# Five of eight query chunks rotated before the first page merge, value pages read back on ScalarE's queue, old pages fetched between layer-0 weights

## The edit

Five query chunks, in place of two, are rotated ahead of the first merge; the sixth stands between the key and the value merges, and two follow. The six fetches of old pages stand between the layer-0 weight blocks 5, 6 and 7 in place of between the first two chunks of scatters. The three value read-backs and the three value stores are issued from ScalarE's queue; the key ones stay on the sync engine's. The first gather of key pages is issued after the first two query scalings and masks, not before them.

```diff
+        Q_FIRST = 5
+        pages = new_rows.rearrange("(j b o) c -> j b o c", j=WR, b=B)
+        def read_back(j, kv):
+            part = slice(TOK * kv, TOK * (kv + 1))
+            return MERGE[j].rearrange("p (o c) -> p o c", o=BLOCK)[:, :, part], pages[j][:, :, part]
...
             sp.wait_ge(rows_out, 16 * NT)
-            for kv in range(2):
-                for j in ORDER:
-                    sp.dma_start(MERGE[j]..., pages[j]...).then_inc(rows_back[kv][j], 16)
-            for i, (kv, j) in enumerate(LAYS):
+            for j in ORDER:
+                sp.dma_start(*read_back(j, 0)).then_inc(rows_back[0][j], 16)
+            for i, j in enumerate(ORDER):
                 sp.wait_ge(laid, i + 1)
-                sp.dma_start(upd[kv][P * j:P * (j + 1), :], BASE[j][kv]).then_inc((upd_k_stored, upd_v_stored)[kv][j], 16)
+                sp.dma_start(upd[0][P * j:P * (j + 1), :], BASE[j][0]).then_inc(upd_k_stored[j], 16)
...
                 w_diag(q)
+                if q == 5:
+                    pool.wait_ge(lhs_set, 1)
+                    pool.wait_ge(kept_w, 4)
+                    pool.wait_ge(tables_k, 4)
+                    pool.wait_ge(tables_q, 4)
+                    pool.wait_ge(lhs_tok_set, 1)
+                    get_base(ORDER[0])
+                if q == 6:
+                    get_base(ORDER[1])
+                    get_base(ORDER[2])
             pool.wait_ge(row_set, 1)
             pool.wait_ge(rows_filled, 16)
-            put_rows(0)
-            pool.wait_ge(lhs_set, 1)
-            pool.wait_ge(kept_w, 4)
-            pool.wait_ge(tables_k, 4)
-            pool.wait_ge(tables_q, 4)
-            for j in ORDER:
-                get_base(j)
-            for n in range(1, KC):
+            for n in range(KC):
                 put_rows(n)
...
-            pool.wait_ge(idx_set, 2)
-            pool.wait_ge(upd_k_stored[ORDER[0]], 16)
-            gather_cache(0, *keys[:3])
...
             mask(0)
             mask(1)
+            pool.wait_ge(idx_set, 2)
+            pool.wait_ge(upd_k_stored[ORDER[0]], 16)
+            gather_cache(0, *keys[:3])
...
-            for n in range(2):
+            for n in range(Q_FIRST):
                 rotate_q(n)
-            for i in range(3):
+            for i in range(WR):
                 lay_back(i)
-            rotate_q(2)
-            for i in range(3, 6):
+            rotate_q(Q_FIRST)
+            for i in range(WR, 2 * WR):
                 lay_back(i)
-            for n in range(3, QC):
+            for n in range(Q_FIRST + 1, QC):
                 rotate_q(n)
...
                 square_q(n)
+                if n == Q_FIRST:
+                    act.wait_ge(rows_out, 16 * NT)
+                    for j in ORDER:
+                        act.dma_start(*read_back(j, 1)).then_inc(rows_back[1][j], 16)
             root_q(QC - 1)
+            for i, j in enumerate(ORDER):
+                act.wait_ge(laid, WR + i + 1)
+                act.dma_start(upd[1][P * j:P * (j + 1), :], BASE[j][1]).then_inc(upd_v_stored[j], 16)
```

More of the change, by code:

```diff
@@ L330, in _ @@
             sp.wait_ge(rows_out, 16 * NT)
-            pages = new_rows.rearrange("(j b o) c -> j b o c", j=WR, b=B)
-            for kv in range(2):
-                for j in ORDER:
-                    sp.dma_start(MERGE[j].rearrange("p (o c) -> p o c", o=BLOCK)[:, :, TOK * kv:TOK * (kv + 1)],
-                                 pages[j][:, :, TOK * kv:TOK * (kv + 1)]).then_inc(rows_back[kv][j], 16)
-            for i, (kv, j) in enumerate(LAYS):
+            for j in ORDER:
+                sp.dma_start(*read_back(j, 0)).then_inc(rows_back[0][j], 16)
+            for i, j in enumerate(ORDER):
                 sp.wait_ge(laid, i + 1)
-                sp.dma_start(upd[kv][P * j:P * (j + 1), :], BASE[j][kv]).then_inc((upd_k_stored, upd_v_stored)[kv][j], 16)
+                sp.dma_start(upd[0][P * j:P * (j + 1), :], BASE[j][0]).then_inc(upd_k_stored[j], 16)
             out_tiles = out.rearrange("(j s) c t -> j (s c) t", s=TPS)
```

## What the kernel has to compute

```python
x = x + einsum('bct,bcd->bdt', x, l0_weights[conditions])      # (128, 32, 256)
q, k, v = project(x, Wq), project(x, Wk), project(x, Wv)       # 8 query heads, 4 key groups of 32
q, k = rope(rms(q, q_norm_scale), pos), rope(rms(k, k_norm_scale), pos)
k_blocks = k_blocks.at[blk, :, off, :].set(k)                  # pages of 16 tokens
v_blocks = v_blocks.at[blk, :, off, :].set(v)
scores = einsum('bghtd,bgsd->bghts', q, k_blocks[block_tables]) * SCALE
p = softmax(where(window_allows, scores, -inf))
x = x + einsum(einsum('bghts,bgsd->bghtd', p, v_blocks[block_tables]), Wo)
```

## Where the time went without the edit

| what | value |
| --- | --- |
| device time, median of 3 runs | 438.76 us |
| the profiled execution: its time, its span | 439.79 us, 437.9 us |
| PE, DVE, ACT, POOL busy (share of the span) | 79%, 79%, 62%, 52% |
| one merge on DVE (COPY_PREDICATED 128x2048) | 2,412 ns |
| DVE from the reciprocal of one query chunk to that of the next (92.16 to 97.22 us) | 5.1 us |
| DVE's last reciprocal of the query chunks | 174.58 us |
| gather from the stored value pages, issue to landing (median) | 5.9 us |
| chain that ended last, by engine | PE 63%, DVE 14%, POOL 8%, issue 7%, DMA 4% |

### Its profile

The page is one execution under the profiler, slowest core; times in us unless marked ns, Lnnn a source line. Parts: engine busy times, 40 slices in busy tenths (PEclk is TensorE's granted clock), DMA queues, the critical chain, the costliest instruction groups (busy, mean ns, idle before and its releaser), DMA issues.

```text
span 437.9 us, 13047 instructions
## 1 busy us (share of the span) xinstructions
PE 345.4 (79%) x5032; PEld 263.8 (60%) x5032; DVE 347.6 (79%) x637; ACT 270.9 (62%) x869; POOL 226.0 (52%) x247
## 2 busy tenths in 40 slices
PE   0389989990002360699999999999999999999996
PEld 0168878870002250367777777777777777777774
DVE  3999976880038999975789898989989898989842
ACT  1257677640002242365788788888888887888882
POOL 1422428877600484454467575757666675756200
PEclk9999999996555885555899999999999999999999
DMA  5999201792299975122234433243424333342101
GB/s 181 272 340 385 97 0 60 276 356 92 92 249 290 414 273 177 30 77 67 61 109 118 132 108 115 91 135 118 117 91 125 106 110 124 92 148 70 50 25 37
DMA packets 39894, 63.61 MB, mean 145 GB/s; under 512 B 12827, under 2 KB 34235, under 8 KB 35424
## 3 DMA queue, kind: packets, MB, share of 16 engines
q0 software_dynamic: 11760, 33.16, 23.7%
q1 hardware_dynamic: 28000, 23.88, 17.7%
q10 hardware_dynamic: 112, 6.29, 4.2%
HBM read 93.08 MB, written 21.50 MB: 262 GB/s over the span
## 4 chain that ended last, share of the span: by engine, by line
PE 63%; DVE 14%; POOL 8%; issue 7%; DMA 4%; ACT 1%; SPq 1%; POOLq 0%; DVEq 0%
PE bank L1066 16%; PE bank L1032 12%; PE bank L1053 8%; PE bank L1044 8%; PE bank L1076 8%; POOL new_rows L388 6%; PE bank L1024 4%; PE bank L940 3%; DMA arena<-new_rows 2%; PE bank L935 2%; DVE arena L690 2%; DVE q_rows L679 2%; DVE arena L673 2%; DVE arena L671 2%; POOL arena L380 2%
## 5 line engine op out<-in xcount | busy, mean ns | idle before, releaser
L712 DVE STREAM_TRANSPOSE arena<-arena 128x1024 f32<-128x1024 f32 x64 | 120.6, 1890 | 0.0
L882 ACT ACTIVATE arena<-bank,arena 128x176 f32<-128x176 f32 x256 | 99.7, 405 | 9.8 <-DVE arena L720 9.8
L720 DVE TENSOR_REDUCE arena<-bank 128x2 f32<-128x352 f32 x128 | 60.0, 509 | 30.3 <-PE bank L1032 30.3
L1066 PEld LDWEIGHTS bank<-arena 88*64 88x64 f32 x2048 | 67.3, 142 | 14.6 <-issue 11.0
L1066 PE MATMUL bank<-arena 88*64 88x32 f32 x2048 | 74.5, 227 | 0.8 <-DVE arena L735 0.2
L889 ACT ACTIVATE arena<-bank 88x512 f32<-88x512 f32 x128 | 69.0, 589 | 3.1 <-PE bank L1044 3.1
L1010 PE MATMUL bank<-wq_t,q_rows 128*128 128x256 f32 x128 | 32.8, 420 | 47.7 <-ACT q_rows L848 47.6
L437 POOL TENSOR_SCALAR arena<-consts,small 128x176 f32<-128x176 f32 x32 | 29.7, 927 | 69.4 <-PE bank L1032 69.3
L895 ACT ACTIVATE arena<-bank 88x512 f32<-88x512 f32 x64 | 38.0, 594 | 40.1 <-PE bank L1053 39.7
L1010 PEld LDWEIGHTS bank<-wq_t,q_rows 128*128 128x128 f32 x128 | 26.7, 213 | 53.4 <-ACT q_rows L848 49.0
L1032 PE MATMUL bank<-arena 32*64 32x176 f32 x1024 | 57.2, 341 | 0.0
(11 more groups left out here) (137 smaller groups left out, 575.0 us busy)
## 6 DMA issues: line engine op xcount, KB each, us to landing
arena<-new_rows SPq DMA_DIRECT2D x6, 1024.0 KB, 10.8
x_res<-in_x SPq DMA_DIRECT2D x4, 1024.0 KB, 8.7
out<-arena SPq DMA_DIRECT2D x32, 128.0 KB, 1.7
updated_k<-arena SPq DMA_DIRECT2D x3, 1024.0 KB, 9.7
updated_v<-arena SPq DMA_DIRECT2D x3, 1024.0 KB, 11.8
consts<-in_consts SPq DMA_DIRECT2D x1, 885.5 KB, 5.2
l_rows<-q_rows SPq DMA_DIRECT2D x1, 512.0 KB, 3.0
new_rows<-arena,ints POOLq DMA_INDIRECT x32, 2.4
```

Source lines behind the costliest of these rows:

```text
L712: dve.transpose(turned[p][:, cols].rearrange("p (g k o) -> p g o k", g=G // 2, o=BLOCK), buf[p][:, cols].rearrange("p (g o d) -> p g o d", ...
L720: ins = dve.tensor_reduce(NMAX[m][:, 2 * r:2 * r + 2], S_PS[2 * c_ + r][:, 0:2 * KEYS].rearrange("p (y k) -> p y k", k=KEYS), AX.X, ALU.min)
L882: ins = act.activation(PR[c_][:, u, :], S_PS[2 * c_ + r][:, KEYS * y:KEYS * (y + 1)], ACT.Exp, bias=NMAX[m][:, u:u + 1], scale=-1.0, accum ...
L1066: ins = pe.matmul(O_PS[c_][64 * x:64 * (x + 1), 64 * y + HD * r:64 * y + HD * (r + 1)], PT[m % 4][0:CH, at_:at_ + 64], VR[n2][0:CH, from_: ...
```

## Expected

One chain ahead of the loop was taken as the bound: GpSimd scatters and fetches, read-back, VectorE work, store, gather. An earlier first value transpose gains 5 to 7 us, up to 12; forecast 431.5 us, range 425 to 436.5.

## Timing with the edit

Faster: a run takes 1.1% less time than it did.

The changed kernel takes 434.54 us, the median of its four executions, beside 438.78 us for the kernel before: a ratio of 0.9894 with a 95% interval of 0.9869 to 0.9919, about 1.1% faster. Some executions of a kernel run at a lower mean clock of TensorE and take longer, one of the changed kernel 451.3 us at a clock of 0.858 beside 0.895 to 0.898 in the others; the ratios leave these out. In the profiled executions the span went from 437.9 to 432.6 us.

A forecast was written before the change was run, and what follows sets the result against it.

The forecast's parts named there:

- The early fetch, said to bring 9.0 us: Ahead of the loop on GpSimd: with old-page fetches moved earlier, the read-back can start near 111.2 us instead of 120.22.
- An even split of the DMA engines between two queues, with no more than 290 GB/s together: Page read-back: both queues share the engines evenly, so the last key page lands near 135.5 us, against 133.9 before.
- VectorE done near 160 us: Ahead of the loop: VectorE's merges and rotations end near 160 us against 174.9 before.
- The value stores near 157 us, behind ScalarE's last root: ScalarE's queue: value stores wait for the last rotation's reduce, near 157 us; they were issued from 143.75 before.
- The first value transpose between 172 and 174 us: Loop start: after about 10 us to land, 1.5 to issue the gather and 6 for it; 178.7 before.
- 5 to 7 us gained: Whole kernel: gain from the earlier first value transpose, with the TensorE-bound loop keeping its length.
- the case in which the two queues move more than one does, or keys come first: Page read-back: over 290 GB/s from two queues together, or keys first, would raise the gain up to 12 us.
- The way to slower: Split and late value stores cost 4 us more each, first value transpose passes 180, about 441 us; slower given 0.05.

## Afterwards

### Why the prediction was right, and which term was mis-sized

The kernel was forecast at 431.5 us, 7.3 less than before, and took 434.5, 4.2 less. The direction and the mechanism hold; the size was taken too large.

The main cause of the outcome is that the value pages on ScalarE's queue give back 10.3 us of the 14.7 us that the rest of the change gains ahead of the loop. With the value pages' read-backs and stores put back on the sync queue, and the rest of the change kept, the first value transpose of the loop starts at 163.96 us, against 178.7 us before the change and 174.29 us with all of it; that kernel took 424.2 and 424.3 us in its two executions at the clock of the profile, 0.904, and 435.7 and 441.1 us in two at a lower one. The early fetch of old pages alone moved that transpose 8.4 us forward, and five rotations first alone moved it 5.2 us: either part by itself brings about as much as the whole change.

**The early fetch, said to bring 9.0 us.** The fetches indeed found room between the layer-0 weight blocks, and the 9.01 us that they took among the scatters went away. But the read-back started 7.1 us earlier, not 9.0. The first scatter was 1.26 us earlier (65.71 to 64.45 us), and the 32 scatters took 1,182 ns each at the mean instead of 1,082, which is 3.2 us: 9.01 + 1.26 - 3.2 = 7.1. Before, part of the time in which VectorE rotates keys was filled by the fetches, 1.50 us apart at the mean; now scatters stand there and are stretched instead. With the early fetch alone the 32 scatters already take 2.1 us more in sum, with the three rotations more the other 1.1. This is the term that was mis-sized: it was taken as a pure shift.

**An even split of the DMA engines between two queues, with no more than 290 GB/s together.** This held. The rate was 290 GB/s, and the last key merge started at 136.31 us, where the prediction had its page land near 135.5. From the issue of the reads that is 23.2 us, beside 24.3 in the prediction, so most of the 2 us by which the read-back was late was made up here. The Trainium skill, page "DMA: Bandwidth & Descriptors", section "Issuing engines are not separate DMA queues", says that the queues of different engines run on the same 16 DMA engines and interleave; the trace agrees, as the two queues moved no more than one did. So value pages that nobody needed yet delayed the key pages: with all reads on one queue, keys first, the last key merge started at 127.44 us. With the value reads alone put back behind the key ones, the stores left on ScalarE's queue, the first value transpose started 7.2 us earlier than with the change.

**VectorE done near 160 us.** It was: its last reciprocal starts at 160.52 us, 14 us earlier than before, and it then idles 9.50 us.

**The value stores near 157 us, behind ScalarE's last root.** They were issued at 156.94 us, though the three merges ended near 146, 149 and 151 us. ScalarE issues in program order, here 0.01 us behind the start of its last root (156.93 us), and that root waits for the reduce of the last rotation. With the stores alone put back on the sync queue they left from 146.27 us, and the first value transpose started 8.2 us earlier; that kernel took 426.6 us.

**The first value transpose between 172 and 174 us, and so 5 to 7 us gained.** It started at 174.29 us, 4.4 us earlier than before. The length was right: from the stores to the transpose the prediction had 10 + 1.5 + 6 = 17.5 us, and 17.35 were measured. The sum was not: 157 + 17.5 is 174.5 us, past the 172 to 174 written down, and a gain of 4.2 us, not 5 to 7. With the loop as before that is 434.6 us, and 434.5 was measured. So the size was lost in this addition and in the step behind it, not in the early fetch. That the sum comes so close is luck in part, since the read-back was 2 us late and the reads made up for most of it. It also needs a loop of unchanged length. The loop kept it here (259.2 and 258.3 us), but with the early fetch alone it took 264.6 us in one profile.

**From 5 to 7 us to a forecast of 431.5.** 5 to 7 us off 438.8 is 432 to 434, and I wrote 431.5 by leaning towards the case in which the two queues move more than one does, or keys come first. Neither happened, and the DMA view of the kernel before gave no ground for the first: one queue kept the engines 90% busy or more at 290 GB/s already.

The way to slower, a first value transpose past 180 us, did not come: the two costs that it needed, the split and the late stores, were about as large as reckoned, and 5.7 us were left.

What stays open: with everything on the sync queue GpSimd waits 9.23 us for a key gather before it issues the value gathers. Whether another order of its gathers gains there was not tried. Nor was the change's move of the first key gather behind the masks tried alone.

### What to carry to other kernels

A second queue does not make full DMA engines faster (here 290 GB/s with one and with two); it takes away the order that one queue gives. When the profile shows the engines full, put what is needed first ahead on one queue. A DMA issued from a computing engine waits for all that stands before it in that engine's program, so ask what its last predecessor waits for. And when a change has several parts, time each alone: here the early fetch or the five rotations alone brought about what the whole change did.

### What the runs showed of the hardware

**Scatters on GpSimd are stretched by VectorE.** In the kernel with the early fetch alone, VectorE is idle from about 96 us on and no later scatter takes over 0.99 us. With five rotations first, two in each 10 us or so take 1.48 and 1.56 us. In the changed kernel one of them starts 0.07 us after a pair of two-input products on VectorE; one that starts 0.06 us before such a pair takes 1.00 us:

```profile
93.03 1.29 DVE L680 TENSOR_TENSOR arena<-q_rows,arena 128x512 f32<-128x512 f32 x2
93.10 1.48 POOL L392 DMA_INDIRECT new_rows<-arena,ints  x1 [0.30 <-issue]
...
98.03 1.00 POOL L392 DMA_INDIRECT new_rows<-arena,ints  x1 [0.30 <-issue]
98.09 1.29 DVE L680 TENSOR_TENSOR arena<-q_rows,arena 128x512 f32<-128x512 f32 x2
```

The Trainium skill, page "SBUF — State Buffer", section "SBUF: two separate sides", tells of a port pair that VectorE and GpSimd share as an exclusive lock, held by whichever instruction starts first, while the other is blocked. For the scatters the trace agrees. For VectorE it does not: its pair took 1.29 us in both cases, so the scatter that had started first did not hold it up.

**The loop starts at half clock, and how long it stays there differs.** In the changed kernel TensorE had stood idle for 33.73 us when it began with the loop at 164.94 us, and the granted clock from 164 to 175 us is 0.50. The view by windows, with TensorE's busy time first and its granted clock and the DMA share behind the engines; first the changed kernel:

```profile
175.00:195.00 20.00, 17.38 (x196) 12.09 (x200) 15.58 (x24) 13.43 (x50) 9.21 (x12) 0.50 0.27 85
195.00:215.00 20.00, 20.00 (x304) 14.59 (x296) 13.91 (x26) 12.83 (x44) 10.18 (x13) 0.76 0.26 77
215.00:235.00 20.00, 20.00 (x383) 15.04 (x380) 18.80 (x38) 17.57 (x59) 14.50 (x18) 1.00 0.35 106
```

Then the second profile of the early fetch alone, and one window of the first:

```profile
170.00:190.00 20.00, 19.36 (x214) 12.79 (x216) 16.82 (x25) 12.29 (x44) 10.64 (x13) 0.50 0.19 59
190.00:210.00 20.00, 20.00 (x230) 14.31 (x232) 10.44 (x19) 10.67 (x40) 8.68 (x11) 0.50 0.14 45
210.00:230.00 20.00, 20.00 (x336) 14.72 (x334) 15.71 (x31) 14.89 (x50) 11.19 (x14) 0.89 0.32 95
...
210.00:230.00 20.00, 20.00 (x236) 14.18 (x229) 10.43 (x20) 9.65 (x33) 6.08 (x8) 0.57 0.23 74
```

The two levels are 1.2 and 2.4 GHz (0.50 and 1.00 in the view), and TensorE was busy nearly all the time at either, 17.38 to 20.00 of 20 us. If the clock rose once from one to the other, a mean of 0.76 in 195 to 215 us puts the rise at 204.6 us, 30.3 us after the first value transpose; 0.89 in 210 to 230 us puts it at 214.4 us, 44 us after it, and 0.57 at 227.2 us, 57 us after it. From the first value transpose to the end these are 258.3, 264.6 and 270.3 us: the rise 14 us later cost about 6 us, more than the whole change gained. Why it came later was not looked into. For changes of this size the place of a step in the timeline tells more than one execution's time.
